# Leaving out TensorE's dummy matmuls in a two-layer perceiver kernel

## Chip, cores and metric

One core of a Trainium2 chip. The time is device microseconds of one execution; times are medians of several runs.

## Reference

64 latent rows of width 128 pass through six residual layers; the context has 6,272 rows.

```python
def reference(x, ctx, ...):
    x = x + L0_xattn(layernorm(x), ctx)  # one head: softmax((Wq q)(Wk ctx)^T / sqrt(128)) (Wv ctx)
    x = x + L0_attn(layernorm(x))        # 16 heads, rotary, causal
    x = x + L0_ffn(layernorm(x))         # 32 experts x 4 sets, each picks its rows by a maximum
    x = x + L1_xattn(layernorm(x), ctx)  # 16 heads of 8 over the context, with a bias by distance
    x = x + L1_attn(layernorm(x))        # 8 heads of 128, rotary, causal
    x = x + L1_ffn(layernorm(x))         # 64 experts, 8 of them per row, and a shared one
    return x
```

## The kernel before

Each layer needs the sum of the one before, so the six layers run in order, and in each of them TensorE, VectorE, ScalarE and GpSimd hand results to one another by semaphores. The first cross-attention (to about 34 us) computes 6,272 scores for each row, takes the softmax and multiplies by the context tiles. From there to 93 us the small layers run, while `fill` puts keys, values and bias of the second cross-attention into TensorE's gaps. The second cross-attention fills 95 to 195 us. The last two layers, from there to the end, have nothing left to fill the gaps with. `keep_clock(n, bank)` issues n matmuls of a zero weight tile with 512 bf16 columns into a PSUM bank that nobody reads at the time; TensorE executes its instructions in the order of the program, so what stands behind them waits until they are issued.

Of the kernel before, what the change touches and what calls it, by code (L numbers as in the profile page):

```python
# [97 lines left out]
def build(nc, ctx_n, ctx_t, first, const, weight, row, bconst, late, ones, f1, f2, waq, wak, wav, wao, up, down, out):  # L98
    with ExitStack() as stack:
        def sb(name, shape, dt=F32):  # L100
            return stack.enter_context(nc.sbuf_tensor(name, shape, dt))
# [13 lines left out]
        BC = sb("bconst_sb", [128, BCONST_N], BF16)  # L115
        xs = [FI[0:T, FIRST["x"][0]:FIRST["x"][1]]] + [sb(f"x{i}", [T, D])[:, :] for i in range(1, 7)]
        ones_row = sb("ones_row", [1, 128])
        zeros = sb("zeros", [128, 128], BF16)
# [13 lines left out]
        PS = stack.enter_context(nc.psum_tensor("PS", [128, 8, 512], F32))  # L132
# [3 lines left out]
        def ready(name):  # L136

            if name not in sems:
                sems[name] = stack.enter_context(nc.semaphore(name))
            return sems[name]  # L140

        def fi(name, p=128):
            return FI[0:p, FIRST[name][0]:FIRST[name][1]]
# [7 lines left out]
        def la(name, p=128):  # L151
            return F12f[0:p, 6208 + LATE[name][0]:6208 + LATE[name][1]]
# [203 lines left out]
        def transpose_xn(pe, i):  # L356
            pe.wait_ge(ready("xn"), i + 1)
            pe.transpose(PS[:, 7, 0:T], xn[:, :], fi("ident", T)[:, 0:T]).then_inc(ready("xnT_ps"), 1)

        @block.tensor  # L360
        def _(pe):
            pe.wait_ge(ready("first_in"), 16)
            ident = fi("ident")

            def keep_clock(n, bank):

                for _ in range(n):
                    pe.matmul(PS[:, bank, :], zeros[:, :], BC[:, 0:512], start=True, stop=True)  # L368


            def fill(slot):
                for u in SLOT_UNITS[slot]:
                    kind, n = UNITS[u]
                    bank = 4 + u % 3
                    if u >= 3:
                        k, m = UNITS[u - 3]
                        if k == "v":
                            pe.wait_ge(ready("v_sb"), m + 1)
                        else:
                            pe.wait_ge(ready("part_rest"), SPLIT_OF[u - 3] + 1)  # L380
                    if kind == "b":
                        by_query = PS[:, bank, :].rearrange("p (h q) -> p q h", h=H)
                        pe.wait_ge(ready("rb_stacked"), 3)
                        for q in range(32 * n, 32 * n + 32):
                            a = 128 * (q // T) - q % T + T - 1
                            mm = pe.matmul(by_query[:, q % 32, :], bc("onehot", 96)[:, a:a + 128],
                                           rbs[:, :], start=True, stop=True)
                        mm.then_inc(ready("part_ps"), 1)
                    elif kind == "k":
                        c, w = CHUNKS[n]  # L390
                        pe.matmul(PS[:, bank, 0:w], we("wkv1")[:, 0:D], CT[:, c:c + w], start=True, stop=True)\  # L391
                            .then_inc(ready("part_ps"), 1)
                    else:
                        for i, t in enumerate(range(2 * n, min(2 * n + 2, NT))):
                            mm = pe.matmul(PS[:, bank, i * 128:i * 128 + 128], CT[:, t * 128:t * 128 + 128],  # L395
                                           we("wkv1")[:, D:2 * D], start=True, stop=True)
                        mm.then_inc(ready("v_ps"), 1)


            pe.wait_ge(ready("pool_set"), 2)  # L400
            pe.wait_ge(ready("bconst_in"), 16)
            keep_clock(6, 0)
            transpose_xn(pe, 0)
            keep_clock(2, 0)
            pe.wait_ge(ready("xnT"), 1)
            pe.matmul(PS[:, 3, 0:T], fi("wqT0"), xnT[:, 0, :], start=True, stop=True).then_inc(ready("q0_ps"), 1)
            keep_clock(2, 0)
            pe.wait_ge(ready("q0"), 1)
            pe.matmul(PS[:, 2, 0:T], fi("wk0"), q0T[:, :], start=True, stop=True).then_inc(ready("qk0_ps"), 1)
            for half in range(2):  # L410
                mm = pe.matmul(PS[64 * half:64 * half + 64, 3, 0:1], q0T[:, :], fi("bk0"), start=True, stop=True)
            mm.then_inc(ready("qb0_ps"), 1)
            keep_clock(1, 0)
            pe.wait_ge(ready("qk0"), 2)

            for b in range(7):
# [12 lines left out]
            def turn_probs(k):  # L429
                b, bank = order[k]  # L430
                pe.wait_ge(ready("p0"), k + 1)
                if k == 1:
                    pe.wait_ge(ready("pT0"), 1)
                if k == 0:
                    pe.wait_ge(ready("xnT"), 1)
                if b == 6:
                    mm = pe.transpose(PS[:, bank, 0:64], P0[0:64, 3072:3200], fi("ident", 64)[:, 0:64])
                else:
                    for i in range(4):
                        a = b * 512 + i * 128  # L440
                        mm = pe.transpose(PS[:, bank, i * 128:i * 128 + 128], P0[:, a:a + 128], ident)  # L441
                mm.then_inc(ready("pT0_ps"), 1)
# [17 lines left out]
            for k in range(8):  # L460
                if k < 7:
                    turn_probs(k)
                if k < 2:
                    keep_clock(3, 6)
                if k >= 1:
                    probs_times_ctx(k - 1)
                if k == 6:

                    pe.transpose(PS[0:1, 5, 0:128], col[:, 8:9], ident).then_inc(ready("m0_row_ps"), 1)
            pe.wait_ge(ready("m0_row"), 2)  # L470
            pe.matmul(PS[:, 5, 0:1], m_row[:, :, :].rearrange("o a t -> o (a t)"), ones_row[:, 0:1],
                      start=True, stop=True).then_inc(ready("m0_col_ps"), 1)
# [41 lines left out]
            for c in range(4):  # L514
                mm = pe.matmul(PS[32 * c:32 * c + 32, 0, 0:128], b_v2[:, c * 32:c * 32 + 32], b_pt[:, c * 128:c * 128 + 128],
                               start=True, stop=True)
# [25 lines left out]
            for v in range(2):  # L542
                for j in range(4):
                    u = 4 * v + j
                    mm = pe.matmul(PS[32 * j:32 * j + 32, v, :], dT[:, u * 32:u * 32 + 32], F12[:, 0, u * 512:u * 512 + 512],  # L545
                                   start=True, stop=True)
# [34 lines left out]
            pe.matmul(PS[:, 0, 0:T], we("wq1"), xnT[:, 0, :], start=True, stop=True).then_inc(ready("q1_ps"), 1)  # L581
            fill("d1")

            keep_clock(1, 7)
            pe.wait_ge(ready("q1_masked"), 3)
            for part in range(3):
                for par in range(2):
                    for m in range(4):
                        r = slice(32 * m, 32 * m + 32)
                        mm = pe.matmul(PS[0:KR, m, par * 128:par * 128 + 128], bc(f"sel{part}{par}")[r, :], q1m[r, part, :],  # L590
                                       start=(part == 0 and par == 0), stop=(part == 2 and par == 1), skip_group_check=True)
            mm.then_inc(ready("q6_ps"), 1)
            keep_clock(2, 7)
            pe.wait_ge(ready("q6_first"), 1)


# [105 lines left out]
            for g in range(8, NC):  # L702
                probs_values(PAIRS - 1, g)
            pe.wait_ge(ready("wvo"), 2)
            keep_clock(1, 3)
            output_rows(PAIRS - 1)
            keep_clock(2, 3)
            pe.wait_ge(ready("o_rows"), PAIRS)
            pe.transpose(PS[:, 0, 0:128], on1[:, :], ident).then_inc(ready("o1T_ps"), 1)
            keep_clock(1, 3)  # L710
            pe.wait_ge(ready("o1T"), 1)
            for a in range(2):
                mm = pe.matmul(PS[0:T, 4, 0:D], on1T[:, a * T:a * T + T], we("wo1"), start=(a == 0), stop=(a == 1))
            mm.then_inc(ready("dx_ps"), 1)


            keep_clock(8, 3)
            transpose_xn(pe, 4)
            keep_clock(1, 3)
            pe.wait_ge(ready("xnT"), 5)  # L720
            pe.wait_ge(ready("wattn_in"), 64)
            for n in range(2):
# [5 lines left out]
            for e in range(2):  # L728
                mm = pe.matmul(PS[64 * e:64 * e + 64, 2, :], xnT[:, 0, :], WVO[:, e * 512:e * 512 + 512], start=True, stop=True)
            mm.then_inc(ready("vw_ps"), 1)  # L730
            keep_clock(1, 3)
            for n in range(2):
                if n == 1:
                    keep_clock(5, 3)
                pe.wait_ge(ready("rope1"), 2 * n + 2)
                for h in range(4 * n, 4 * n + 4):
                    mm = pe.transpose(PS[:, 4 + n, (h % 4) * 128:(h % 4) * 128 + 128], e_r[:, h * 128:h * 128 + 128], ident)
                mm.then_inc(ready("qkT1_ps"), 1)

            for h in range(H1):  # L740
                if h % 4 == 0:
                    pe.wait_ge(ready(f"qkT1_{h // 4}"), 1)
                a, n = h // 4, h % 4
                mm = pe.matmul(PS[64 * a:64 * a + 64, 6, n * T:n * T + T], e_qkT[:, h, 0:T], e_qkT[:, h, T:2 * T], start=True, stop=True)
            mm.then_inc(ready("s1_ps"), 1)
            keep_clock(10, 5)
            pe.wait_ge(ready("p1"), 1)
            for j in range(2):
                mm = pe.transpose(PS[:, 0, j * 128:j * 128 + 128], e_s[:, j * 128:j * 128 + 128], ident)
            mm.then_inc(ready("pT1_ps"), 1)  # L750
            keep_clock(1, 5)
            pe.wait_ge(ready("pT1"), 1)
            pe.wait_ge(ready("vw"), 1)
            for a in range(2):
                for j in range(2):
                    p = 2 * a + j
                    mm = pe.matmul(PS[0:T, 3, 0:D], e_pT[:, j * 128 + a * T:j * 128 + a * T + T], e_vw[:, p * 128:p * 128 + 128],
                                   start=(p == 0), stop=(p == 3))
            mm.then_inc(ready("dx_ps"), 1)


            keep_clock(8, 5)
            transpose_xn(pe, 5)
            keep_clock(1, 5)
            pe.wait_ge(ready("xnT"), 6)
            pe.wait_ge(ready("moe_in"), 80)
            pe.matmul(PS[:, 6, 0:E], xn2, la("routerT"), start=True, stop=True).then_inc(ready("router_ps"), 1)
# [3 lines left out]
                    .then_inc(ready("up_ps"), 1)  # L771
            pe.matmul(PS[0:T, 4, 0:256], xnT[:, 0, :], la("sup"), start=True, stop=True).then_inc(ready("sup_ps"), 1)

            keep_clock(8, 5)

            def down(n):

# [7 lines left out]
            for n in range(4):  # L785
                pe.wait_ge(ready("hid"), n + 1)
                for i in range(4):
                    mm = pe.transpose(PS[:, n, i * 128:i * 128 + 128], f_h[:, n * 512 + i * 128:n * 512 + i * 128 + 128], ident)
                mm.then_inc(ready("hidT_ps"), 1)
                keep_clock(0 if n == 0 else 0, 5)  # L790
                if n >= 1:
                    down(n - 1)
                if n == 2:
                    pe.wait_ge(ready("hs"), 1)
                    for i in range(2):
                        mm = pe.transpose(PS[:, 5, i * T:i * T + T], f_hs[0:T, i * 128:i * 128 + 128], fi("ident", T)[:, 0:T])
                    mm.then_inc(ready("hsT_ps"), 1)
                if n == 3:
                    pe.wait_ge(ready("hsT"), 1)
                    for i in range(2):  # L800
                        pe.matmul(PS[0:64, 7, 0:D], f_hsT[:, i * T:i * T + T], la("sdn")[:, i * 128:i * 128 + 128],
                                  start=False, stop=False)
# [614 lines left out]
```

## Time and profile before

| what | value |
|---|---|
| median of 3 runs | 233.58 us (232.95 to 236.66) |
| profiled execution: time, span | 234.71 us, 232.9 us |
| mean granted clock of TensorE | 0.934 |
| TensorE matmuls busy | 196.7 us (84%), 2217 instructions |
| VectorE, ScalarE busy | 145.6 us (63%), 99.4 us (43%) |
| line 368, the dummy matmuls | 62 records, 19.2 us busy |
| chain that ended last | TensorE 54%, VectorE 29%, issue 10% |

The span is the part of the execution that the trace covers. A granted clock of 1.00 is 2.4 GHz, 0.50 is 1.2 GHz. Busy time counts dummies as work. The chain is followed back from the last instruction, each step to what released it.

### The profile page before, as it was taken

What the parts mean: (1) busy time and instruction counts of PE and PEld (TensorE: products, weight loads), DVE (VectorE), ACT (ScalarE), POOL (GpSimd) and SP (SyncE); (2) the same over time, 40 slices, a digit from 0 to 9 for tenths busy, and PEclk for the clock granted to TensorE, in tenths of its full rate; (3) what the DMA queues carried; (4) which work ended last, traced back from release to release, by engine and by line L of the source; (5) the groups of instructions that cost most, each with busy time, mean ns of one, the idle gap of its engine ahead of it and who ended that gap; (6) DMA issues with size and microseconds to landing.
All of it is one profiled execution on the core that took longest, in us unless ns stands there. A gap on an engine that the chain in (4) does not pass through costs nothing.

```text
span 232.9 us, 5322 instructions
## 1 busy us (share of the span) xinstructions
PE 196.7 (84%) x2217; PEld 124.7 (54%) x2222; DVE 145.6 (63%) x370; ACT 99.4 (43%) x205; POOL 24.4 (10%) x32
## 2 busy tenths in 40 slices
PE   1986988575838979987999699999999998987994
PEld 0423752222228468744667376767677794253363
DVE  2363445789575354699688759888898332665740
ACT  2007005246344325523557447657666762110750
POOL 3000002645442310000000000000000000000000
PEclk9997999799795599997699979999999999999999
DMA  7999990004556374599999972999000000000000
GB/s 233 421 345 290 399 405 19 1 0 106 207 125 196 150 172 178 139 188 164 182 173 341 194 158 59 176 341 396 28 4 0 3 3 3 0 0 0 3 0 6
DMA packets 12478, 33.81 MB, mean 145 GB/s; under 512 B 1112, under 2 KB 7448, under 8 KB 11097
## 3 DMA queue, kind: packets, MB, share of 16 engines
q1 hardware_dynamic: 12022, 32.22, 49.8%
q10 hardware_dynamic: 434, 1.27, 1.4%
q8 instruction: 17, 0.28, 0.5%
q14 instruction: 5, 0.04, 0.1%
HBM read 28.64 MB, written 4.85 MB: 144 GB/s over the span
## 4 chain that ended last, share of the span: by engine, by line
PE 54%; DVE 29%; issue 10%; ACT 3%; DMA 2%; POOL 1%; POOLq 0%; DVEq 0%; ACTq 0%
DVE mx L1193 10%; PE PS L654 9%; PE PS L642 8%; PE PS L615 6%; PE PS L391 3%; PE PS L395 3%; DVE xn L351 3%; PE PS L368 3%; PE PS L452 3%; PE PS L419 2%; DVE scratch L960 2%; PE PS L781 2%; PE PS L441 2%; DMA bconst_sb<-bconst_dram 2%; PE PS L545 1%
## 5 line engine op out<-in xcount | busy, mean ns | idle before, releaser
L1193 DVE TENSOR_REDUCE mx<-PS 128x1 f32<-128x512 f32 (+1 forms) x104 | 63.0, 652 | 12.7 <-PE PS L615 11.6
L891 ACT ACTIVATE f<-PS 128x512 f32<-128x512 f32 (+1 forms) x104 | 53.6, 572 | 38.1 <-PE PS L642 37.6
L654 PE MATMUL PS<-f,v_ones 128*17 128x128 f32 x784 | 29.2, 284 | 2.0 <-issue 1.9
L654 PEld LDWEIGHTS PS<-f,v_ones 128*17 128x17 f32 x784 | 20.8, 100 | 7.8 <-issue 5.6
L368 PE MATMUL PS<-bconst_sb,zeros 128*128 128x512 bf16 x62 | 19.2, 432 | 5.1 <-DMA bconst_sb<-bconst_dram 4.8
L642 PE MATMUL PS<-q_stacked,ctxN 99*128 99x128 bf16 x196 | 21.4, 229 | 1.0 <-DVE q_stacked L1173 0.8
L642 PE MATMUL PS<-q_stacked,k_parts 99*128 99x128 bf16 x196 | 20.6, 223 | 0.8 <-DVE q_stacked L1173 0.5
L309 POOL TENSOR_TENSOR rstd<-vareps,first_sb 64x1 f32<-64x1 f32 x6 | 3.3, 547 | 167.5 <-DVE vareps L347 167.5
L615 PE MATMUL PS<-ctxN,q_stacked 96*128 96x512 bf16 (+1 forms) x52 | 19.7, 398 | 1.2 <-DVE mx L1193 0.7
L615 PE MATMUL PS<-k_parts,q_stacked 96*128 96x512 bf16 (+1 forms) x52 | 19.4, 382 | 0.0
L642 PEld LDWEIGHTS PS<-q_stacked,ctxN 99*128 99x128 bf16 x196 | 14.5, 102 | 8.1 <-issue 4.1
L642 PEld LDWEIGHTS PS<-q_stacked,k_parts 99*128 99x128 bf16 x196 | 14.2, 99 | 6.4 <-issue 2.6
L395 PE MATMUL PS<-weight_sb,ctxT 128*128 128x128 f32 x98 | 15.6, 297 | 0.9 <-DVE scratch L960 0.9
L391 PE MATMUL PS<-ctxT,weight_sb 128*128 128x512 f32 (+1 forms) x26 | 15.4, 698 | 0.5 <-DVE scratch L960 0.5
L317 POOL TENSOR_TENSOR k_parts<-scratch,k_parts 128x512 bf16<-128x512 f32 (+1 forms) x13 | 14.1, 1097 | 14.5 <-ACT k_parts L822 14.5
L395 PEld LDWEIGHTS PS<-weight_sb,ctxT 128*128 128x128 f32 x98 | 13.5, 202 | 2.8 <-DVE scratch L960 1.9
L834 ACT ACTIVATE v_ones<-PS 128x256 f32<-128x256 f32 (+1 forms) x25 | 9.3, 378 | 10.5 <-PE PS L395 9.9
L368 PEld LDWEIGHTS PS<-bconst_sb,zeros 128*128 128x128 bf16 x67 | 6.6, 110 | 12.1 <-DMA first_sb<-first_dram 4.7
L822 ACT ACTIVATE k_parts<-scratch 128x512 bf16<-128x512 f32 (+1 forms) x13 | 7.8, 599 | 7.7 <-DVE scratch L960 7.6
L846 ACT ACTIVATE scratch<-PS,cols 128x512 f32<-128x512 f32 (+1 forms) x7 | 4.4, 634 | 14.3 <-DVE cols L1008 14.3
L840 ACT ACTIVATE k_parts<-PS 128x512 bf16<-128x512 f32 (+1 forms) x13 | 7.4, 566 | 5.8 <-PE PS L391 5.8
L1016 DVE COPY scratch<-PS 128x512 f32<-128x512 f32 (+1 forms) x7 | 4.4, 625 | 8.1 <-PE PS L441 7.2
(261 smaller groups left out, 283.8 us busy)
## 6 DMA issues: line engine op xcount, KB each, us to landing
f<-f_dram SPq DMA_DIRECT2D x2, 2048.0 KB, 13.3
ctxT<-ctx_t_dram SPq DMA_DIRECT2D x5, 512.0 KB, 8.7
ctxN<-ctx_n_dram SPq DMA_DIRECT2D x5, 512.0 KB, 7.3
k_parts<-k_rows SPq DMA_DIRECT2D x4, 588.0 KB
ctxT<-up_dram SPq DMA_DIRECT2D x2, 1024.0 KB, 13.6
scratch<-down_dram SPq DMA_DIRECT2D x2, 1024.0 KB, 14.9
k_rows<-k_parts SPq DMA_DIRECT2D x3, 640.0 KB
k_parts<-k_rows SPq DMA_DIRECT2D x4, 392.0 KB
```

The costliest lines, as they stand in the source:

```text
L317: gp.tensor_tensor(out=part_dst(i, 2), in0=as_part(rest(i), i), in1=part_dst(i, 1), op=ALU.subtract).then_inc(ready("part_low"), 1)
L368: pe.matmul(PS[:, bank, :], zeros[:, :], BC[:, 0:512], start=True, stop=True)
L391: pe.matmul(PS[:, bank, 0:w], we("wkv1")[:, 0:D], CT[:, c:c + w], start=True, stop=True)\
L395: mm = pe.matmul(PS[:, bank, i * 128:i * 128 + 128], CT[:, t * 128:t * 128 + 128], we("wkv1")[:, D:2 * D], start=True, stop=True)
L615: mm = pe.matmul(PS[:, bank, 0:w], Q6[0:KR, hp * 128:hp * 128 + 128], k6[hp % STACKS][0:KR, c:c + w], start=True, stop=n > 0)
L642: mm = pe.matmul(PS[:, bank, i * 128:i * 128 + 128], k6[hp % STACKS][0:KR + ONES, t * 128:t * 128 + 128], Q6[0:KR + ONES, hp * 128:hp * 12 ...
L654: mm = pe.matmul(PS[32 * i:32 * i + 17, 6 + hp % 2, 0:128], VX[:, 4 * g + i, hp, :], Pr[:, k % PROB_SLOTS, i * 128:i * 128 + 128], start=( ...
L822: ac.activation(part_dst(i, 1), as_part(rest(i), i), ACT.Copy).then_inc(ready("part_mid"), 1)
L834: ac.activation(VX[:, 2 * n:2 * n + w // 128, :, 0:16].rearrange("p t h d -> p (t h) d"), PS[:, bank, 0:w].rearrange("p (t d) -> p t d", d ...
L840: ac.activation(part_dst(i, 0), as_part(PS[:, bank, 0:SPLIT_COLS[i][2]], i), ACT.Copy).then_inc(ready("part_high"), 1)
L891: ac.activation(Pr[:, k % PROB_SLOTS, 0:w], PS[:, MAX_BANKS + k % ST_BANKS, 0:w], ACT.Exp).then_inc(ready("probs"), 1)
L1193: ve.tensor_reduce(mx1[:, b, n:n + 1], PS[:, k % MAX_BANKS, 0:w], X, ALU.max).then_inc(ready("part_max"), 1)
```

## The change

All calls of `keep_clock`, and the function, are left out. Nothing else is changed: all waits stay where they were.

```diff
-            def keep_clock(n, bank):
-
-                for _ in range(n):
-                    pe.matmul(PS[:, bank, :], zeros[:, :], BC[:, 0:512], start=True, stop=True)
...
             pe.wait_ge(ready("bconst_in"), 16)
-            keep_clock(6, 0)
             transpose_xn(pe, 0)
-            keep_clock(2, 0)
             pe.wait_ge(ready("xnT"), 1)
...
-            keep_clock(2, 0)
             pe.wait_ge(ready("q0"), 1)
...
-            keep_clock(1, 0)
             pe.wait_ge(ready("qk0"), 2)
...
                     turn_probs(k)
-                if k < 2:
-                    keep_clock(3, 6)
                 if k >= 1:
                     probs_times_ctx(k - 1)
...
-            keep_clock(1, 7)
             pe.wait_ge(ready("q1_masked"), 3)
...
-            keep_clock(2, 7)
             pe.wait_ge(ready("q6_first"), 1)
...
             pe.wait_ge(ready("wvo"), 2)
-            keep_clock(1, 3)
             output_rows(PAIRS - 1)
-            keep_clock(2, 3)
             pe.wait_ge(ready("o_rows"), PAIRS)
...
-            keep_clock(1, 3)
             pe.wait_ge(ready("o1T"), 1)
...
-            keep_clock(8, 3)
             transpose_xn(pe, 4)
-            keep_clock(1, 3)
...
-            keep_clock(1, 3)
             for n in range(2):
-                if n == 1:
-                    keep_clock(5, 3)
                 pe.wait_ge(ready("rope1"), 2 * n + 2)
...
-            keep_clock(10, 5)
             pe.wait_ge(ready("p1"), 1)
...
-            keep_clock(1, 5)
             pe.wait_ge(ready("pT1"), 1)
...
-            keep_clock(8, 5)
             transpose_xn(pe, 5)
-            keep_clock(1, 5)
             pe.wait_ge(ready("xnT"), 6)
...
-            keep_clock(8, 5)
...
-                keep_clock(0 if n == 0 else 0, 5)
```

## Rows read from the trace of the kernel before

**Rows 1.** Timeline of TensorE, front: start us, us, engine, line, operation, tiles, [idle before]

```profile
4.78 2.72 PE L368 MATMUL PS<-bconst_sb,zeros 128*128 128x512 bf16 x6 [4.78 <-DMA bconst_sb<-bconst_dram]
...
19.02 0.27 PE L437 MATMUL PS<-first_sb,scratch 64*128 64x64 f32 x1 [2.23 <-ACT scratch L846]
```

**Rows 2.** Windows: stretch, length, busy us of five engines, granted clock, DMA share, GB/s

```profile
20.00:21.00 1.00, 0.78 (x4) 0.76 (x4) 0.00 (x0) 1.00 (x5) 0.00 (x0) 0.50 1.19 291
...
23.00:24.00 1.00, 1.00 (x12) 0.76 (x12) 0.23 (x1) 0.00 (x0) 0.00 (x0) 1.00 1.21 292
```

**Rows 3.** Timeline of the tail, as in rows 1

```profile
207.87 2.11 PE L368 MATMUL PS<-bconst_sb,zeros 128*128 128x512 bf16 x9 [0.16 <-issue]
...
210.72 0.44 PE L749 MATMUL PS<-first_sb,ctxN 128*128 128x128 f32 x2 [0.74 <-DVE ctxN L1257]
...
211.67 1.09 PE L757 MATMUL PS<-ctxN 128*64 128x128 f32 x8 [0.30 <-DVE ctxN L1259]
```

## Prediction

> The kernel is one chain of dependent layers. TensorE stands on it almost everywhere up to 34 us, and in the tail after 194 us it takes turns with VectorE. The change acts in these two stretches; between them TensorE has enough work of its own to set its clock.
>
> What is removed saves little. The first six dummies run 0.42 us apart, end at about 7.4 us and hold back the first transpose, whose input was ready at 6.2 us [rows 1]; with the later ones of the query chain and the three after the first probability transposes I count at most 2.5 us. In the tail they save nothing: the dummies from 207.87 us end before VectorE releases the next transpose at 210.72 us [rows 3].
>
> What is lost is the clock. After 2.23 us without a matmul [rows 1] the granted clock was 0.50, and it was 1.00 again only at 23 us, after some 3.5 us of work, dummies included [rows 2]. At 0.50 (1.2 GHz) matmuls take double. In front, the context scores would start about 1 us earlier but run their first 3 to 4 us at half rate, and the probability stage stays slow longer: together about +0.5 us.
>
> In the tail, without dummies, TensorE is idle for 2.0, 1.5, 3.0, 2.1 and 2.0 us between its own bursts, so the clock should fall at about 200 us and again later. Doubling what stands on the chain: the first pair of query and key products +1.1, the head transposes and scores +1.2, turning the probabilities and the value products +1.4 [rows 3], the transposes and the router +0.6, and the expert up products, half hidden behind the routing on VectorE, +1.6: about +6 us. The down products, dense after the up products, should be back at full clock.
>
> Strongest way to the other side: the clock holds through gaps of about 2 us, as it did through 1.7 us at 84 us; then only the front's saving counts and the time is 232 us, not slower.
>
> Predicted: 240.0 us, from 235.5 to 244.5. Chances: faster by over 2% 0.01, within 2% 0.27, slower by over 2% 0.72.

## The result, and the profile after

Without the dummies the kernel took 237.68 us (median of 4 runs, 235.86 to 241.09), beside 235.03 us (4 runs, 232.95 to 236.66) with them: a ratio of 1.0158, interval 1.0079 to 1.0236. Slower, by less than forecast. Medians in this document are over all runs; ratios leave out disturbed ones, so the two can differ, here by up to 0.9 of a per cent.

The profiled execution took 235.86 us with a span of 234.0 us. Its page, engine and granted clock lines:

```profile
span 234.0 us, 5195 instructions
...
PE 185.0 (79%) x2155; PEld 122.9 (53%) x2155; DVE 145.5 (62%) x370; ACT 98.8 (42%) x205; POOL 24.4 (10%) x32
...
PEclk9998899589795799999999999999999997785799
```

TensorE did 11.7 us less, and nothing was gained by it. The calls in the diff issue 67 dummies, 20 of them early and 47 in the tail; the trace before has 67 weight loads on their line, but only 62 matmul records. Of the last ten clock digits, all 9 before, five are now 7, 7, 8, 5, 7. To see what that costs, both executions are cut at the same two instructions: the first product of the second cross-attention and the row sums of its last head. The second stretch below, the tail, runs from there to the start of the last product of the kernel.

Windows of the kernel before (stretch, length, busy us of five engines, granted clock, DMA share, GB/s):

```profile
95.19:195.19 100.00, 94.09 (x1448) 67.94 (x1448) 75.11 (x176) 57.06 (x114) 0.00 (x0) 0.95 0.63 148
195.19:229.52 34.33, 30.79 (x206) 16.09 (x208) 18.42 (x65) 9.30 (x19) 1.08 (x2) 1.00 0.00 0
```

Windows of the kernel after, same two stretches:

```profile
94.56:192.80 98.24, 90.59 (x1447) 65.67 (x1447) 74.80 (x176) 56.77 (x114) 0.00 (x0) 1.00 0.63 151
192.80:230.61 37.81, 25.76 (x162) 14.13 (x162) 18.59 (x65) 9.04 (x19) 1.08 (x2) 0.77 0.00 1
```

The tail grew by 3.48 us at a mean clock of 0.77. The stretch ahead of the second cross-attention shrank by 0.63 us, and the second cross-attention by 1.76 us: in this one execution its clock never fell, where that of before had fallen twice. So the two spans differ by only 1.1 us. The experiments show that the 1.76 us lie within what this stretch varies by from one execution to the next.

Where the clock fell and rose in the tail, windows of 1 us:

```profile
194.00:195.00 1.00, 0.61 (x5) 0.41 (x4) 0.29 (x1) 0.00 (x0) 0.00 (x0) 1.00 0.00 0
195.00:196.00 1.00, 0.06 (x1) 0.00 (x0) 0.80 (x4) 0.00 (x0) 0.00 (x0) 0.73 0.00 0
196.00:197.00 1.00, 0.00 (x0) 0.00 (x0) 0.34 (x2) 0.00 (x0) 0.54 (x1) 0.50 0.00 0
...
202.00:203.00 1.00, 1.00 (x6) 0.23 (x3) 1.00 (x4) 0.10 (x1) 0.00 (x0) 0.85 0.00 0
203.00:204.00 1.00, 0.43 (x4) 0.19 (x2) 0.96 (x3) 1.00 (x2) 0.00 (x0) 1.00 0.00 0
...
209.00:210.00 1.00, 0.69 (x2) 0.29 (x2) 0.23 (x1) 0.00 (x0) 0.00 (x0) 0.56 0.00 0
...
219.00:220.00 1.00, 1.00 (x6) 0.28 (x4) 0.88 (x5) 0.41 (x1) 0.00 (x0) 0.82 0.00 0
```

Two stretches at half clock, from about 195.5 to 202.3 us and from 209.1 to 219.4 us. What stood in them, TensorE's timeline in the tail (start us, us, engine, line, operation, tiles, [idle before]):

```profile
197.13 0.36 PE L358 MATMUL PS<-first_sb,xn 64*128 64x64 f32 x1 [2.08 <-DVE xn L351]
197.88 1.11 PE L705 MATMUL PS<-scratch,xnT 128*64 128x512 f32 x1 [0.38 <-DVE xnT L354]
...
198.79 1.06 PE L705 MATMUL PS<-scratch,xnT 128*64 128x512 f32 x1
...
199.64 1.06 PE L705 MATMUL PS<-scratch,xnT 128*64 128x512 f32 x1
...
202.78 0.66 PE L715 MATMUL PS<-first_sb,ctxN 128*128 128x128 f32 x4
...
209.29 0.69 PE L726 MATMUL PS<-first_sb,ctxN 128*128 128x128 f32 x2 [3.00 <-DVE ctxN L1229]
210.49 1.97 PE L733 MATMUL PS<-ctxN 128*64 128x128 f32 x8 [0.52 <-DVE ctxN L1231]
...
218.53 1.01 PE L743 MATMUL PS<-ctxT,xnT 128*64 128x512 f32 x1
...
219.37 0.59 PE L743 MATMUL PS<-ctxT,xnT 128*64 128x512 f32 x1
...
219.80 0.59 PE L743 MATMUL PS<-ctxT,xnT 128*64 128x512 f32 x1
...
224.32 1.09 PE L754 MATMUL PS<-scratch,ctxN 128*64 128x128 f32 x16 [1.12 <-ACT ctxN L897]
```

Four of the same rows before:

```profile
200.21 0.64 PE L724 MATMUL PS<-scratch,xnT 128*64 128x512 f32 x1
...
200.69 0.59 PE L724 MATMUL PS<-scratch,xnT 128*64 128x512 f32 x1
...
203.54 0.66 PE L737 MATMUL PS<-first_sb,ctxN 128*128 128x128 f32 x4 [0.21 <-DVE ctxN L1241]
...
223.23 1.09 PE L781 MATMUL PS<-scratch,ctxN 128*64 128x128 f32 x16
```

The transposes and value products that answer to [rows 3] now take 0.69 and 1.97 us. Query and key products start 0.91 and then 0.85 us apart at half clock, where the first two stood 0.48 us apart before. The head transposes at 202.78 us run at 0.66 us, as before: by then the clock was back. The expert up products go from 0.84 us apart to 0.43 in the middle of the row.

In front, the two matmuls that answer to [rows 1] or follow from them, with two of the context scores between them:

```profile
6.22 0.34 PE L358 MATMUL PS<-first_sb,xn 64*128 64x64 f32 x1 [6.22 <-DVE xn L351]
...
10.18 1.06 PE L409 MATMUL PS<-ctxT,qk 128*64 128x512 f32 x1
...
11.04 1.06 PE L409 MATMUL PS<-ctxT,qk 128*64 128x512 f32 x1
...
19.65 0.27 PE L427 MATMUL PS<-first_sb,scratch 64*128 64x64 f32 x1 [2.19 <-ACT scratch L818]
```

The first transpose starts 1.21 us earlier; the first one behind the softmax, 0.63 us later, because the context scores between them began at half rate: they started at 9.27 us and ran some 0.85 us apart until 14.45 us, where they stood 0.43 us apart before. The clock column shows 1.00 in that stretch all the same, so there the spacing has to be read. After them the low clock came later than in [rows 2], for as long:

```profile
21.00:22.00 1.00, 1.00 (x6) 0.73 (x6) 0.69 (x1) 1.00 (x3) 0.00 (x0) 0.69 1.20 290
22.00:23.00 1.00, 1.00 (x10) 0.77 (x10) 0.66 (x1) 1.00 (x5) 0.00 (x0) 0.50 1.19 289
...
24.00:25.00 1.00, 1.00 (x6) 0.71 (x4) 0.00 (x0) 0.00 (x0) 0.00 (x0) 0.60 1.52 413
```

The last product of the first cross-attention starts at 33.49 us, before at 33.74.

### The profile page after: what moved, and what is told of

It reads as the page before. It is cut to its first block, busy times and chain, and to the rows that moved or that the text cites. A ratio compares the mean times of both kernels' runs of the same rounds, so it can differ in the third digit from the quotient of the medians.

```text
span 234.0 us, 5195 instructions
## 1 busy us (share of the span) xinstructions
PE 185.0 (79%) x2155; PEld 122.9 (53%) x2155; DVE 145.5 (62%) x370; ACT 98.8 (42%) x205; POOL 24.4 (10%) x32
## 4 chain that ended last, share of the span: by engine, by line
PE 51%; DVE 28%; issue 12%; ACT 4%; POOL 2%; DMA 2%; POOLq 0%; DVEq 0%; ACTq 0%
DVE mx L1165 10%; PE PS L640 9%; PE PS L628 7%; PE PS L601 5%; PE PS L442 3%; DVE xn L351 3%; PE PS L389 3%; PE PS L385 2%; PE PS L409 2%; DVE scratch L932 2%; PE PS L431 2%; PE PS L754 2%; DMA first_sb<-first_dram 2%; PE PS L743 2%; PE PS L380 1%
## 5 line engine op out<-in xcount | busy, mean ns | idle before, releaser
L640 PE MATMUL PS<-f,v_ones 128*17 128x128 f32 x784 | 28.1, 274 | 2.7 <-issue 2.6
L628 PE MATMUL PS<-q_stacked,ctxN 99*128 99x128 bf16 x196 | 20.2, 220 | 1.0 <-DVE q_stacked L1145 0.8
L601 PE MATMUL PS<-ctxN,q_stacked 96*128 96x512 bf16 (+1 forms) x52 | 18.5, 370 | 2.0 <-DVE mx L1165 0.9
L601 PE MATMUL PS<-k_parts,q_stacked 96*128 96x512 bf16 (+1 forms) x52 | 18.8, 369 | 0.0
L628 PEld LDWEIGHTS PS<-q_stacked,ctxN 99*128 99x128 bf16 x196 | 13.6, 97 | 7.3 <-issue 2.8
L358 PE MATMUL PS<-first_sb,xn 64*128 64x64 f32 x6 | 2.0, 330 | 17.2 <-DVE xn L351 17.2
L358 PEld LDWEIGHTS PS<-first_sb,xn 64*128 64x128 f32 x6 | 1.0, 164 | 19.0 <-DVE xn L351 12.8
```

Source lines behind the costliest of these rows:

```text
L601: mm = pe.matmul(PS[:, bank, 0:w], Q6[0:KR, hp * 128:hp * 128 + 128], k6[hp % STACKS][0:KR, c:c + w], start=True, stop=n > 0)
L628: mm = pe.matmul(PS[:, bank, i * 128:i * 128 + 128], k6[hp % STACKS][0:KR + ONES, t * 128:t * 128 + 128], Q6[0:KR + ONES, hp * 128:hp * 12 ...
L640: mm = pe.matmul(PS[32 * i:32 * i + 17, 6 + hp % 2, 0:128], VX[:, 4 * g + i, hp, :], Pr[:, k % PROB_SLOTS, i * 128:i * 128 + 128], start=( ...
```

## The experiments

Theory A: the tail's clock is the whole cost. Rival B: the early dummies, by the front's clock, are part of it. In the diffs, + and - are against the kernel with all dummies unless said otherwise.

### Early dummies out, tail kept

```diff
-            keep_clock(6, 0)
...
-            keep_clock(2, 0)
...
-            keep_clock(2, 0)
...
-            keep_clock(1, 0)
...
-                if k < 2:
-                    keep_clock(3, 6)
...
-            keep_clock(1, 7)
...
-            keep_clock(2, 7)
```

> Only the 20 dummies ahead of 100 us (query chain, first probability stage, and the three around the head selection of the second cross-attention) are left out; those of the tail stay. Theory A, the tail's clock is the cost: the tail, from the last head's output rows to the last product, takes 34.3 us as before (37.8 us with all dummies out), the front is about 0.3 us earlier at the last product of the first cross-attention (33.5 instead of 33.7 us), and the time is 0 to 1 us under that of before unless the clock falls in the second cross-attention, which moves by up to 2 us. Theory B, the front's clock is the cost: the time is 2.5 us or more over before, as with all dummies out.

235.51 us (4 runs) beside 235.37 (7 runs): 1.0022 (0.9912 to 1.0131). No cost like that of the whole change, but the interval is wide. In the profiled execution, at 240.34 us the longest of the four, the tail took 34.35 us, as expected; the last product of the first cross-attention started at 34.14 us and not at 33.5. The kernel was measured again, below.

### Tail dummies out, early ones kept

```diff
-            keep_clock(1, 3)
-            output_rows(PAIRS - 1)
-            keep_clock(2, 3)
+            output_rows(PAIRS - 1)
...
-            keep_clock(8, 3)
             transpose_xn(pe, 4)
...
-            keep_clock(10, 5)
...
-            keep_clock(8, 5)
             transpose_xn(pe, 5)
...
-            keep_clock(8, 5)
```

(and the smaller ones between them, among them the five between the two head turns)

> Only the 42 dummies of the tail, after 194 us, are left out; the early ones stay. Theory A, the tail's clock is the cost: granted clock 0.50 in two stretches of the tail, the tail takes 37.8 us instead of 34.3, and the time is 3 to 4 us over before (ratio about 1.015). Theory B, the front's clock is the cost: the time is within 1 us of before.

240.41 us (4 runs): 1.0237 (1.0143 to 1.0331). Windows, same two stretches as above:

```profile
96.70:197.22 100.52, 92.89 (x1448) 67.12 (x1447) 75.17 (x176) 56.96 (x114) 0.00 (x0) 0.97 0.62 147
197.22:235.68 38.46, 27.32 (x162) 14.52 (x162) 18.71 (x65) 9.27 (x19) 1.08 (x2) 0.73 0.00 0
```

The tail is 4.13 us longer than that of before, at 0.73. That is 1.8% of 235.37 us and inside the interval: the tail's dummies alone bring the whole loss, and B as the main cause falls. The time rose by more than the expected 3 to 4 us: the medians differ by 5.04 us. The clock fell earlier in the tail than with all dummies out, at about 198.5 us, ahead of the output product:

```profile
198.83 1.11 PE L710 MATMUL PS<-weight_sb,o1T 128*64 128x128 f32 x4 [0.38 <-DVE o1T L1210]
```

That matmul group took 0.65 us both before and with all dummies out.

### Only three groups of the tail put back

Against the kernel without any dummies:

```diff
+            keep_clock(8, 3)
             transpose_xn(pe, 4)
...
+            keep_clock(10, 5)
             pe.wait_ge(ready("p1"), 1)
...
+            keep_clock(8, 5)
             transpose_xn(pe, 5)
```

> All dummies are left out except three groups of the tail: 8 behind the output product of the second cross-attention, 10 behind the head scores, 8 behind the value products; they stand just where, with all dummies out, the matmuls pause longest (2.1, 3.0 and 2.1 us). Theory A, the clock falls after such pauses and its fall is the whole cost: the granted clock stays 1.00 from 195 us to the end, the tail takes at most 34.8 us instead of 37.8, and the time is 2.5 to 3.5 us under that with all dummies out, so at or 1 us below that of before. Rival, the short pauses count as well: the clock falls in the tail all the same, and half or more of the 3.5 us stays.

236.11 us (4 runs) beside 235.37: 1.0071 (0.9996 to 1.0145). Windows:

```profile
94.32:195.26 100.94, 93.53 (x1447) 67.45 (x1447) 74.99 (x176) 56.94 (x114) 0.00 (x0) 0.97 0.63 147
195.26:230.94 35.68, 27.58 (x186) 15.70 (x188) 18.42 (x65) 9.31 (x19) 1.08 (x2) 0.95 0.00 1
...
220.00:222.00 2.00, 0.07 (x1) 0.07 (x2) 1.83 (x7) 2.00 (x6) 0.00 (x0) 1.00 0.00 0
222.00:226.00 4.00, 4.00 (x27) 3.15 (x28) 1.68 (x3) 1.28 (x3) 0.00 (x0) 0.57 0.01 4
```

26 dummies of 67 bring back 2.13 of the 3.48 us. The expectation of at most 34.8 us missed, and so did that of a time no longer than before: behind the up products, where the fourth large group had stood, TensorE did nothing for 2 us, and the first down products then ran at a clock of 0.57. Up to 194 us this kernel is instruction for instruction the one after the change. Its second cross-attention took 100.94 us, that one's 98.24: the 1.76 us by which the profile after looked better lie within what one program does from one execution to the next.

### A fourth group put back

```diff
+            keep_clock(8, 5)

             def down(n):
```

> As the kernel with three groups of tail dummies put back, plus the 8 behind the expert up products, so 34 of 62 dummies; those ahead of 194 us and the single ones between the small steps of the tail stay out. Theory A, the pause of 2.0 us between the up products and the first turning of the expert hidden values let the clock fall at 222 us in the kernel with three groups, and that fall was its remaining 1.35 us: the granted clock is 1.00 from 195 us to the end, the tail takes 34.3 to 34.6 us (three groups 35.7, all dummies out 37.8, before 34.3), and the time is within 1% of before. Rival, the many small groups matter too: the clock still falls somewhere in the tail, and it takes 35 us or more.

238.16 us (4 runs) beside 233.98 (7 runs): 1.0235 (1.0110 to 1.0359). That did not fit A. The tail of the profiled execution (236.04 us) comes nearer to it:

```profile
196.13:230.88 34.75, 29.24 (x192) 15.99 (x195) 18.43 (x65) 9.30 (x19) 1.08 (x2) 0.95 0.00 1
...
206.00:207.00 1.00, 0.48 (x4) 0.42 (x4) 0.46 (x2) 0.00 (x0) 0.00 (x0) 1.00 0.00 0
207.00:208.00 1.00, 1.00 (x11) 0.79 (x9) 0.69 (x1) 0.00 (x0) 0.00 (x0) 0.67 0.00 0
```

34.75 us, 0.42 over before and 0.15 over the most that A expected, and the down products at full clock again. But the clock still fell once, at about 207.3 us, with no long pause ahead of it. TensorE's timeline there:

```profile
206.51 0.66 PE L722 MATMUL PS<-first_sb,ctxN 128*128 128x128 f32 x4 [1.40 <-DVE ctxN L1223]
207.10 1.97 PE L729 MATMUL PS<-ctxN 128*64 128x64 f32 x16
```

The five dummies between the two head turns, left out here, stood in that pause of 1.40 us. They cannot be the whole reason: with three groups put back the same matmuls, with the same pause of 1.40 us from 204.2 us on, ran at a clock of 1.00.

### The two that disagreed, again on one chip

The same kernels as the first and the fourth experiment.

> A repetition, beside the next one on the same chip, of the kernel in which only the dummies ahead of 100 us are out: 1.002 of before the first time, while the kernel with these out and four groups of the tail put back measured 1.024, of which its tail explains 0.2 percent in the trace. Theory A, the early dummies are worth nothing and the rest is how often the clock falls in the second cross-attention in single executions: ratio 0.99 to 1.01, the first products of the second cross-attention start at 94 to 97 us, and it takes 98 to 101 us depending on its clock falls. Rival, the early dummies carry a cost that the first measurement missed: ratio 1.015 or more.

236.27 us (12 runs, 231.02 to 242.24) beside 234.05 (23 runs, 230.09 to 238.91): 1.0010 (0.9910 to 1.0109). Windows:

```profile
93.58:192.39 98.81, 92.68 (x1446) 67.10 (x1447) 74.91 (x176) 56.85 (x114) 0.00 (x0) 0.97 0.63 150
192.39:226.73 34.34, 30.80 (x206) 16.10 (x208) 18.42 (x65) 9.31 (x19) 1.09 (x2) 1.00 0.00 1
```

With the tail's dummies in place the tail is 34.34 us at a clock of 1.00, whatever the front did. The second cross-attention began at 93.58 us, a little ahead of the expected 94 to 97.

> A repetition of the kernel with only four groups of the tail's dummies (34 of 62). Theory A, its tail is all but repaired and its earlier 1.024 came from executions with more clock falls before 194 us: ratio within 1 percent of the one with the whole tail kept beside it, tail from the last head's output rows to the last product at most 35 us. Rival, leaving out the small groups of the tail costs as well: ratio 1 percent or more above the one with the whole tail kept, and the tail takes over 35.5 us.

236.87 us (12 runs, 233.40 to 242.50): 1.0057 (1.0005 to 1.0109). The earlier 1.0235 was not met again; the ratio is within 0.5% of the kernel beside it. The profiled execution, at 237.72 us one of the longer ones, had a tail of 36.04 us with two falls of the clock, so this part of the expectation missed: four groups do not hold the clock in every execution.

```profile
196.51:232.55 36.04, 30.76 (x192) 16.26 (x195) 18.41 (x65) 9.30 (x19) 1.08 (x2) 0.91 0.00 1
```

## Why the prediction was right in direction and too high

The change takes out all matmuls whose only effect is to keep TensorE busy. The forecast was 240.0 us, 2.7% slower, from 235.5 to 244.5; measured were 237.68 us, and a ratio of 1.0158 (1.0079 to 1.0236).

The main cause is TensorE's clock in the last two layers. With the dummies the granted clock is 1.00 (2.4 GHz) from the last head of the second cross-attention to the end, and this tail takes 34.33 us; without them the clock is 0.50 (1.2 GHz) in two stretches, 0.77 in the mean, and the tail takes 37.81 us. With only the tail's dummies out the kernel was slower by 2.4% (1.4 to 3.3%), and its tail took 38.46 us; with only the early ones out, 0.1% (-0.9 to 1.1%) in the longer of two measurements, and its tail took 34.34 us.

Point by point:

- **That dummies in the tail save nothing when they go.** Right. TensorE did 5 us less there (30.79 us busy before, 25.76 after), and counted from the start of the tail no instruction of the chain started more than 0.03 us earlier; VectorE and GpSimd set when the next matmul can run.
- **That the clock falls twice in the tail.** Right, though the first fall came earlier than the forecast 200 us. It fell about 0.4 us after the output product ended at 195.1 us, in a pause of 2.08 us, and again at 209.1 us, at the end of one of 3.00 us. The Trainium skill, TensorE: Matmul & The Clock Gate, Part 1, says that the throttled state is the default and that activity releases it. The trace agrees: the granted clock was 1.00 again at 203 us, with TensorE at work almost without a break from 197.9 us on.
- **The sum for the tail, about +6 us.** This is the step that failed: it measured +3.48 us. The five terms, by the starts of the same instructions in both traces, counted from the start of the tail: first query and key products +0.95, read at VectorE's first instruction on them (forecast 1.1), head transposes and scores +0.01 (1.2), probabilities and value products +1.13 (1.4), transposes and router +0.35 (0.6), expert up products +1.04 (1.6), down products 0. The head transposes were priced at half clock, but the long run of products ahead of them had brought the clock back at about 202.3 us, 0.5 us before they began. With only the tail's dummies out it came back later, 0.7 us after the first of them had begun. Still, from the first query product to the end of the scores that kernel took 8.40 us, as did the one with all dummies out, against 7.50 before: the head transposes come in two groups of four, the second group waits for VectorE, and by then the clock was back. Within the up products the clock was back at 219.4 us. VectorE's routing hid their delay up to the first turning of the expert hidden values, 6.03 us behind the first up product in both traces; the 1.04 us came behind it, where the down products waited 1.12 us for ScalarE, which had waited for the up products. The prediction used that a dense run restores the clock for the down products alone.
- **About +0.5 us in front.** Its direction was not borne out, and its size is below what the runs can tell. The first transpose started 1.21 us earlier, the first exponential 0.63 us later, as the context scores ran at half rate for 5.2 us and not for the forecast 3 to 4, and the first product of the second cross-attention 0.63 us earlier than before. In the six profiled executions without the early dummies that product started anywhere from 93.58 to 98.26 us, and in the one before at 95.19.
- **Nothing in between.** The trace after shows 98.24 us for the second cross-attention and the one before 100.00. Kernels with the very same instructions up to 194 us as the one after took 98.24 to 102.57 us there in six executions, so this is how executions differ, and not the change. The granted clock alone does not order them: one took 98.81 us at a mean clock of 0.97 and another 101.88 us at 0.98. The Trainium skill, TensorE: Matmul & The Clock Gate, Part 1, says that the monitor behind the clock runs freely and does not begin anew with the kernel, so the moment of a change varies from run to run. These executions agree: in that stretch the clock fell first at about 106.3 us in one, at 127.2 us in another and not at all in a third.
- **The way to the other side, that the clock holds through pauses of 2 us.** It did not. It held for most of the 3.00 us at 206.3 us, but fell at its end.
- **The chances.** The likeliest class, over 2% slower, was given 0.72; the ratio of 1.0158 lies below it, though its interval reaches into it. Had the two dense runs been credited with the clock that they restore, with nothing for the head transposes and half of the 1.6 us for the up products, the tail would have come to about +4 us and the forecast to under 2%, by an estimate from the terms above.

What stays open: the worth of the early dummies below 1%. The two measurements with only them out gave 1.0022 (0.9912 to 1.0131) and 1.0010 (0.9910 to 1.0109), while the medians of the longer one differ by 0.9%. Which of the small groups in the tail are needed was not tried one by one: with only the four largest groups of the tail back (34 dummies of 67) the tail took 34.75 us in one profile and 36.04 us in another, and the kernel measured 1.0235 and then 1.0057 of before. What sets the length of the second cross-attention in a single execution stays open too.

## What to carry to other kernels

Where small matmuls alternate with other engines, price them at half clock only until some way into the first run of products that keeps TensorE busy without a break; from there on price them at full clock, up to the next thin stretch. In the tails without dummies the clock came back 4.4 and 3.4 us behind the first query and the first up product in one execution, and 6.0 and 5.7 us behind them in another, so such a price has a range. Dummies pay where they stand in front of matmuls that are on the chain and do not delay them: here in the last 34 us, where they were worth 3.5 us. Follow the price to the engine that waits, too: here VectorE's routing hid the slow up products, and what they cost came through ScalarE. Compare two traces by stretches cut at the same instructions; the whole spans here differed by 1.1 us, the stretch that the change acts on by 3.48.

## What the runs showed of the hardware that was not expected

- It does not take a pause of 2 us for the clock to fall. With four large groups of dummies back, it fell at 207.3 us behind a stretch in which the longest pause was 1.40 us. With the tail's dummies out, it fell at about 198.5 us with no pause over 0.53 us in the two microseconds ahead, and the output product took 1.11 us instead of 0.65. Thin work without a long pause was enough there. It was not each time: with three large groups back, the same matmuls with the same pause of 1.40 us kept a clock of 1.00.
- Time at half clock is not time lost. After the change the tail's mean clock of 0.77 means 17.4 us of its 37.81 us at half clock (2 x 0.23 x 37.81), and the tail lost 3.48 us, as TensorE was idle or off the chain in much of it. The Trainium skill, TensorE: Matmul & The Clock Gate, Terms, puts the penalty at about the throttled time multiplied by the share of pulses held back. By that it would be half of 17.4, an estimate of 8.7 us; the measurement decides, and here that product is only an upper bound.
